# Bias beside the weights, a place of its own for each step, and C rows read back from DRAM, in a two-layer kernel with a selective scan

### What is the reference?

```
# layer 0
xn = layernorm(x)
s  = attention(xn)                      # 512 x 512 scores, diagonal masked
g  = silu(top-2-of-8 experts(xn))       # dense: 128 -> 256 -> 128 for all 8 experts
x  = x + s * g
# layer 1
xn = layernorm(x)
h  = rmsnorm(xn) ; xi, z = split(h @ in_proj.T)      # 2 x 256 channels
xi = silu(causal_conv4(xi) + conv_b)
dt, B, C = split(xi @ x_proj.T)                      # 8, 16 and 16 rows of 512
delta = softplus(dt @ dt_proj.T + dt_proj_b)
state[n] = state[n] * exp(delta * A[n]) + delta * B[n] * xi    # n = 0..15, along the tokens
y = sum_n state[n] * C[n] + xi * D
s = (y * silu(z)) @ out_proj.T + xn
e = argmax(xn @ centroids.T)            # one of 8 experts for each token
g = silu(alpha * (xn + relu(layernorm(xn)*gamma[e]+beta[e]) @ W1[e].T + b1[e]) @ W2[e].T + b2[e]) + ...)
x = x + s * g
```

### What does the change do?

Four things are changed together. (1) The first bias of the routed experts lies in four more columns beside each expert's weights, comes in the same DMA, and is added by ScalarE as the bias operand of four ReLUs of 128x128 in place of one of 128x512; its preparation with beta is done with 32 products of one column. (2) The 16 C rows of a batch are copied to SBUF, written to DRAM, and each is read back with a broadcast over 128 partitions into one of three buffers. (3) Every step has a place for each batch (a map for ten pairs of group and batch, the same fraction otherwise), in place of rounds with slots, and the statistics of the two norms have buffers of their own. (4) Two steps of VectorE move to ScalarE: the first of the convolution, and the scaling of the attention output; the products of the latter are split into four steps.

```diff
+C_BUFS = 3
-    ("F", "c", 0, -0.0500, -11.6209, -4, -3, -2, 0),
+    ("S", "c", 0, 0.03417, 7, 1, -3, None),
+WARP = {
+    ("A", 0): ((0.0000, -2.7977), (0.3093, -2.1820), (0.4139, -1.8207), (0.7644, -1.8157), (0.8304, -1.3726), (1.0000, -1.1946)),
+    ("A", 1): ((0.0000, -0.9910), (0.0967, -0.6689), (0.2507, -0.3546), (0.7904, -0.1369), (1.4488, 0.0629), (1.4598, 0.1554)),
...
+    ("C", 6): ((0.0000, 7.0004), (0.2184, 7.1261), (0.7330, 7.9878), (0.7922, 9.9445), (1.0375, 10.1721)),
+}
+PLACES = sorted((place(r[0], b, r[3]), k, b) for k, r in enumerate(ROWS) for b in range(NB if r[0] != "P" else 1))
...
-        hs = sb("hs", [128, 2, H1])
+        hs = sb("hs", [128, 2, H1 + HC])
-        Cs = sb("Cs", [128, 2, T])
+        Cs = sb("Cs", [128, C_BUFS, T])
...
# SyncE
+                elif g == "S" and name == "c":
+                    if k == 0:
+                        sp.wait_ge(sig["c_out"], b.of(16, 16))
+                    r = b.of(NS, k)
+                    since(sp, sig["P"], NH * (r - C_BUFS + 1))
+                    sp.dma_start(Cs[:, r % C_BUFS], c_dram[par, k:k + 1].broadcast_to([128, T])).then_inc(c_ld[r % C_BUFS], 16)
+                elif g == "H" and name == "cw":
+                    sp.wait_ge(sig["c_rows"], b.of(1, 1))
+                    sp.dma_start(c_dram[par], bc_rows[NS:2 * NS]).then_inc(sig["c_out"], 16)
...
# TensorE
                     for c in range(HC):
-                        r = w[:, c * 128:(c + 1) * 128]
-                        mm(r, b1p[:, c * 128:(c + 1) * 128], sel_b[:, bass.ds(e, 1)].broadcast_to([96, 128]),
-                           start=True, stop=False)
-                        last = mm(r, w1s[:, i % 2, c * 128:(c + 1) * 128], xsT[:, i // 4 % 2, i % 4 * 128:(i % 4 + 1) * 128],
-                                  start=False, stop=True)
+                        last = mm(w[:, c * 128:(c + 1) * 128], w1s[:, i % 2, c * 128:(c + 1) * 128],
+                                  xsT[:, i // 4 % 2, i % 4 * 128:(i % 4 + 1) * 128], start=True, stop=True)
...
-                elif name == "c":
-                    if i == 0:
-                        pe.wait_ge(sig["bc3"], b.of(1, 1))
-                    mm(w[:], row_of(NS + i), bc3[:, par], start=True, stop=True).then_inc(ready[g], 1)
...
# ScalarE
-                    go(hsT[:, i % 2], w[:], ACT.Relu).then_inc(fr, 1)
+                    for c in range(HC):
+                        last = go(hsT[:, i % 2, c * 128:(c + 1) * 128], w[:, c * 128:(c + 1) * 128], ACT.Relu,
+                                  bias=w1s[:, i % 2, H1 + c:H1 + c + 1])
+                    last.then_inc(fr, 1)
-                elif name == "c":
-                    since(act, sig["P"], b.of(STEPS, NH * (i - 1)))
-                    go(Cs[:, i % 2], w[:], ACT.Copy).then_inc(fr, 1)
+                    go(bc_rows, w[0:2 * NS], ACT.Copy).then_inc(sig["c_rows"], 1)
+                    go(cv[:, i], w[:], ACT.Identity, scale=W["conv_w"][:, k:k + 1], bias=W["conv_b"][:, i:i + 1]
+                       ).then_inc(sig["cv_a"], 1)
+                        last = go(s_tok[:, t], w[:, t * 128:(t + 1) * 128], ACT.Copy, scale=rs[:, t:t + 1])
# VectorE
-                    lk[g](V.tensor_scalar(cv[:, i], w[:], cw[:, k:k + 1], W["conv_b"][:, i:i + 1], ALU.mult, ALU.add))
-                    V.tensor_tensor(s_tok, tiles(w[:]), rs[:].unsqueeze(2).broadcast_to([128, NT, D]), ALU.mult
-                                    ).then_inc(fr, 1)
# GpSimd
                 if h == 0:
-                    emptied(pool, "F", ("c", n), b)
+                    r = b.of(NS, n)
+                    pool.wait_ge(c_ld[r % C_BUFS], 16 * (r // C_BUFS + 1))
```

More of the change, by code:

```diff
@@ L12 @@
+import math
 from contextlib import ExitStack
@@ L58 @@
 ROWS = [
[133 rows of a table removed]
-]
-PLACES = sorted((max(0.0, r[3]), k) for k, r in enumerate(ROWS))
-ORDER = [(ROWS[k][0], ROWS[k][1:3]) for _, k in PLACES]
-RAMP = [(ROWS[k][0], ROWS[k][1:3]) for _, k in sorted((r[4], k) for k, r in enumerate(ROWS))]
-LATER = {e: {(r[0], r[1:3]): r[col] for r in ROWS} for e, col in (("act", 5), ("dve", 6), ("pool", 7))}
-def order_of(it):
-    return RAMP if it.reg is None and it.plus < 0 else ORDER
-assert ORDER.index(("A", ("gT", 0))) < ORDER.index(("A", ("s", NT - 1)))
-NO_BANK = {("A", k) for k in ("xin", "ln0", "gate", "silu")} | {
-    ("H", k) for k in ("keep", "fetch", "ln1", "u", "ln", "du", "put")} | {("C", "xr"), ("C", "y")} | {
-    ("F", k) for k in ("w", "ld", "st", "get", "ft", "silu")}
@@ L210 @@
-AHEAD = {"A": 2, "H": 1, "F": 0, "C": -1}
-def groups_of(it):
-    return "".join(g for g in "AHFC" if 0 <= it + AHEAD[g] < NB)
-def slots(groups, engine):
-    out = [[] for _ in range(STEPS)]
-    for t, k in PLACES:
-        g, s = ROWS[k][0], ROWS[k][1:3]
-        if g in groups:
-            late = 0 if engine == "pe" else LATER[engine][g, s]
-            out[max(0, min(STEPS - 1, int(t * STEPS) + late))].append((g, s))
-    return out
-JOBS = {g: [s for gg, s in ORDER if gg == g and (g, s[0]) not in NO_BANK] for g in "AHFC"}
@@ L229 @@
-BANK = {(r[0], r[1:3]): r[8] for r in ROWS if r[8] is not None}
-SPARE = 3
-assert BANK["C", ("op", 0)] < SPARE - 1 and all(BANK["F", x] < SPARE - 1 for x in JOBS["F"])
-assert all([j for j in ORDER if BANK.get(j) == k][-1][0] != "C" for k in range(BANKS))
-IN_BANK = {g: [[s for s in JOBS[g] if BANK[g, s] == k] for k in range(BANKS)] for g in "AHFC"}
-LINKS = {("dve", "A"): 32, ("dve", "H"): 48, ("pool", "A"): 2, ("pool", "H"): 8}
[260 rows of a table added]
+]
+WARP = {
[10 rows of a table added]
+}
+AHEAD = {"A": 2, "H": 1, "S": 0, "F": 0, "C": -1, "P": 0}
@@ new lines, with place @@
+LAG = {"pe": None, "sp": None, "act": 4, "dve": 5, "pool": 6}
+SPARE = 3
+def place(g, b, x):
+    points = WARP.get((g, b))
+    if points is None:
+        return x + (b - AHEAD[g])
+    k = 0
+    while k + 2 < len(points) and x > points[k + 1][0]:
+        k += 1
+    (x0, y0), (x1, y1) = points[k], points[k + 1]
+    return y0 + (x - x0) * (y1 - y0) / (x1 - x0)
+PLACES = sorted((place(r[0], b, r[3]), k, b) for k, r in enumerate(ROWS) for b in range(NB if r[0] != "P" else 1))
+ORDER = [(ROWS[k][0], ROWS[k][1:3], b) for _, k, b in PLACES]
@@ new lines, in program, with bank_of @@
+def program(engine):
+    if LAG[engine] is None:
+        return ORDER
+    steps = []
+    for t, k, b in PLACES:
+        r = ROWS[k]
+        late = place(r[0], b, (math.floor(r[3] * STEPS) + r[LAG[engine]]) / STEPS)
+        steps.append((round(late * STEPS, 3), t, k, (r[0], r[1:3], b)))
+    if engine == "dve":
+        steps += [(b * STEPS + i, -9.0, i, ("S", ("scan", i), b)) for b in range(NB) for i in range(STEPS)]
+    return [x[3] for x in sorted(steps)]
+def bank_of(g, step, b):
+    k = BANK[g, step]
+    return k if b - AHEAD[g] < NB - 1 else k % 2
@@ new lines @@
+BANK = {(r[0], r[1:3]): r[7] for r in ROWS if r[7] is not None}
+TAKEN_AT = {("A", ("o", 0)): ("o", NT - 1)}
+READY = {}
+EMPTY = {}
+BEFORE = {}
+LAST_IN = {}
+for _g, _s, _b in ORDER:
+    if (_g, _s) in BANK:
+        READY[_g, _s, _b] = 1 + sum(1 for g, s, b in READY if g == _g)
+    _job = _g, TAKEN_AT.get((_g, _s), _s), _b
+    if _job[:2] in BANK and _job not in EMPTY:
+        _k = bank_of(*_job)
+        EMPTY[_job] = 1 + sum(1 for j in EMPTY if j[0] == _g and bank_of(*j) == _k)
+        BEFORE[_job] = LAST_IN.get(_k)
+        LAST_IN[_k] = _job
@@ L256, in is_ @@
     def is_(self, n):
-        return self.reg is None and self.plus == n
+        return self.n == n
 CONSTS = {
@@ L334, in build @@
         gates = sb("gates", [128, NT, E])
-        gTf = sb("gTf", [E, T])
-        midp = sb("midp", [96, T], BF16)
+        gT_midp = sb("gT_midp", [128, T])
+        gTf = gT_midp[0:E]
+        midp = gT_midp.bitcast(BF16)[0:96, 0:T]
         hid = sb("hid", [128, 4, T])
         acc = sb("acc", [128, NT, D])
+        stats1 = sb("stats1", [128, NT, 6])
+        mv1 = sb("mv1", [128, NT, 2])
+        ve1 = sb("ve1", [128, NT])
+        rstd1 = sb("rstd1", [128, NT])
         q2 = sb("q2", [128, NT])
@@ L383, in build @@
         loads = {k: sem("load_" + k) for k in ("small", "ffn0", "mamba", "ffn1")}
-        ready = {g: sem("ready" + g) for g in "AHFC"}
-        free = {g: [sem(f"free{g}{k}") for k in range(BANKS)] for g in "AHFC"}
-        chain = {k: sem("chain_%s_%s" % k) for k in LINKS}
-        prep_act, prep_pe, prep_dve, prep_own, prep_memset = (sem("prep_" + k) for k in ("act", "pe", "dve", "own", "memset"))
+        ready = {g: sem("ready" + g) for g in "AHSFC"}
+        free = {g: [sem(f"free{g}{k}") for k in range(BANKS)] for g in "AHSFC"}
+        chain = {(e, g): sem("chain_%s_%s" % (e, g)) for e in ("dve", "pool") for g in "AH"}
+        prep_act, prep_pe, prep_dve, prep_own = (sem("prep_" + k) for k in ("act", "pe", "dve", "own"))
         sig = {n: sem(n) for n in (
-            "x_in", "stats", "mean0", "rstd0", "xn0", "smax", "g_in", "g_exp", "gates", "gT", "hot",
[1 row of a table removed]
```

(258 more changed lines are left out.)

434 lines of the change are left out of this document (147 added, 287 removed), and 400 rows, old and new, of tables (ROWS, WARP, sig).

### What did one profiled run look like?

One profiled execution on the slowest core, in us unless ns is written; L12 is line 12 of the kernel. 1 busy time (PEld: TensorE's weight loads), 2 busy tenths in 40 slices (PEclk: granted clock), 3 DMA queues, 4 the chain that ended last, 5 costly groups with the idle time before them and its releaser, 6 DMA issues.

```text
span 1080.4 us, 16900 instructions
## 1 busy us (share of the span) xinstructions
PE 925.1 (86%) x5056; PEld 619.7 (57%) x5056; DVE 850.3 (79%) x1635; ACT 598.3 (55%) x1107; POOL 562.2 (52%) x501
## 2 busy tenths in 40 slices
PE   5979879997799959997799959998799957894994
PEld 3644556765566635765567636765467735552671
DVE  4245767899878988799878889799888896988974
ACT  3324536567465746567465656567465654655551
POOL 0010105548464675548564584548654586668654
PEclk9988889999899989999699989999699988887997
DMA  8100001111111121111101121111201121102211
GB/s 275 41 20 1 20 30 40 47 40 56 59 39 48 42 64 39 57 40 57 59 31 47 37 79 40 51 37 58 67 30 48 35 71 59 54 30 69 78 64 30
DMA packets 60856, 56.52 MB, mean 52 GB/s; under 512 B 6290, under 2 KB 47746, under 8 KB 60258
## 3 DMA queue, kind: packets, MB, share of 16 engines
q1 hardware_dynamic: 58722, 51.25, 14.3%
q0 software_dynamic: 2048, 4.20, 1.2%
HBM read 19.58 MB, written 12.78 MB: 30 GB/s over the span
## 4 chain that ended last, share of the span: by engine, by line
PE 59%; DVE 20%; issue 8%; POOL 5%; ACT 5%; DMA 2%; SPq 1%; DVEq 0%; POOLq 0%; ACTq 0%
PE work L699 9%; PE work L705 9%; PE work L738 7%; PE yacc L772 6%; DVE st L1218 6%; PE work L747 5%; PE work L628 3%; DVE acc L1103 3%; PE work L649 2%; POOL st L1393 2%; PE work L613 2%; PE work L736 2%; PE b_row L763 2%; DVE b_row L1211 2%; PE work L676 1%
## 5 line engine op out<-in xcount | busy, mean ns | idle before, releaser
L1393 POOL TENSOR_TENSOR st<-st,Cs 128x512 f32<-128x512 f32 x249 | 319.3, 1287 | 317.8 <-DVE st L1218 241.0
L855 ACT ACTIVATE dA<-delta,Aneg 128x512 f32<-128x512 f32 x256 | 178.3, 712 | 11.3 <-DVE st L1218 11.0
L772 PE MATMUL yacc<-st,w_ident 128*128 128x512 f32 x256 | 144.1, 647 | 28.1 <-POOL st L1393 20.0
L1218 DVE TENSOR_TENSOR_SCAN st<-dA,dbu 128x512 f32<-128x512 f32 x128 | 154.9, 1210 | 4.3 <-ACT dA L855 3.8
L1218 DVE TENSOR_TENSOR_SCAN st<-dA,b_row 128x512 f32<-128x512 f32 x123 | 148.9, 1211 | 2.2 <-POOL y L1400 1.5
L705 PEld LDWEIGHTS work<-w_w2a,hid 128*128 128x128 f32 x1024 | 123.3, 194 | 29.9 <-issue 15.2
L738 PE MATMUL work<-xsT,hs 128*128 128x128 f32 x704 | 136.9, 318 | 0.0
L855 ACT ACTIVATE hid<-work,w_b1a 128x512 f32<-128x512 f32 x128 | 87.8, 686 | 84.4 <-PE work L699 84.4
L1400 POOL TENSOR_TENSOR y<-y,st 128x512 f32<-128x512 f32 x105 | 133.5, 1272 | 0.6
L699 PE MATMUL work<-xnT,w_w1a 128*128 128x512 f32 x256 | 128.8, 604 | 5.3 <-DVEq L1108 2.3
L705 PE MATMUL work<-w_w2a,hid 128*128 128x128 f32 x1024 | 128.1, 279 | 0.4 <-DVEq L1108 0.4
(11 more groups left out here) (200 smaller groups left out, 1404.0 us busy)
## 6 DMA issues: line engine op xcount, KB each, us to landing
hs<-w_w1f SPq DMA_DIRECT2D x88, 256.0 KB, 2.3
xs_in<-xs_dram SPq DMA_DIRECT2D x16, 256.0 KB
ys_dram<-ys SPq DMA_DIRECT2D x16, 256.0 KB, 2.4
x_in<-in_x_dram SPq DMA_DIRECT2D x8, 256.0 KB, 2.8
w_w1f<-in_w1f_dram SPq DMA_DIRECT2D x1, 2048.0 KB, 8.2
w_w2f<-in_w2f_dram SPq DMA_DIRECT2D x1, 2048.0 KB, 12.7
kept_dram<-x_tok SPq DMA_DIRECT2D x8, 256.0 KB, 2.5
xr<-kept_dram SPq DMA_DIRECT2D x8, 256.0 KB
```

What stands on the lines that cost most here:

```text
L772: mm(yacc[:], ident[:], state(s), start=False, stop=(n == NS - 1)).then_inc(sig["y_sum0"], 1)
L855: return nc.scalar.activation(out, in_, func, **k)
L1218: V.tensor_tensor_scan(state(s), dA[:, s % DECAYS], (dbu0, rows_bank(n, b))[h][:], 0.0, ALU.mult, ALU.add).then_inc(sig["scan"], 1)
L1393: G.tensor_tensor(state(s), state(s), Cs[:, n % 2], ALU.mult).then_inc(sig["P"], 1)
```

### How long did it take before?

| | before |
|---|---|
| time, median of 3 | 1081.34 us |
| profiled execution: its time / its span | 1082.32 / 1080.4 us |
| TensorE busy | 925.1 us (86%), 5056 matmuls |
| VectorE busy | 850.3 us (79%) |
| ScalarE busy | 598.3 us (55%) |
| GpSimd busy | 562.2 us (52%) |
| mean granted clock of TensorE | 0.925 of full speed |
| chain that ended last, by engine | PE 59%, DVE 20%, issue 8%, POOL 5%, ACT 5%, DMA 2% |
| mean busy share of the DMA engines in mid-kernel | 0.14 to 0.16 |
| one read of 256 KB of weights (x88), issue to landing | 2.3 us |
| VectorE, first step of the convolution, L1137, 128x512 x16 | 807 ns each |
| VectorE, attention output times 1/sum, L1113, 128x512 x8 | 692 ns each |
| ScalarE, 128x128 copy scaled by a column (L855, hx) | 391 ns each |
| first / last product of the second half's output, L1231 | at 285.4 / 1069.2 us |

### What happened to the run time?

Change in run time: -5.7%.

The changed kernel takes 1018.19 us (median of four runs, 1013.65 to 1025.09) against 1081.32 us: a ratio of 0.9426, 95% interval 0.9379 to 0.9473, or 63 us less. The forecast was 989 us, within 950 to 1035.

The account below looks back on a forecast made before the run. TensorE was taken to bound the kernel before, VectorE after. Seven periods 10 us shorter give 70 us, ramp and tail 22: 1081 - 70 - 22 = 989 us, 8 times in 10 between 950 and 1035.

Parts of the forecast that it names:

- 133 us off TensorE: Whole kernel: bias products (81.3 us) and spreading of C (51.5 us) leave TensorE, 16.6 us a batch, leaving about 85.
- the freed time is a gain wherever it falls: Mid-kernel period: TensorE's 102 busy us drop by 16.6 a batch, taken as shortening the period to 102 us.
- VectorE becomes the limit: Mid-kernel period: VectorE loses 2.3 us a batch, keeps about 92 us and bounds the kernel, with TensorE at about 90.
- The period: Mid-kernel: 102 us a period, 10 less than 112; seven periods give 70 us.
- 10 us of idle time: Mid-kernel period: VectorE can't be full, since the limiting engine before idled for 10 us of a period.
- Ramp and tail: Start and end of the kernel: places of their own cut both, together by 22 us.
- a falling clock in mid-kernel: Mid-kernel: TensorE's granted clock 0.86 against 0.92 would make its 85 us a period about 90.
- ScalarE's ReLUs: Each batch: 44 small ReLUs at 274 ns replace 11 at 595, adding about 5.5 us to ScalarE.
- The rival, SyncE's order,: SyncE's in-order queue: C reads behind expert-tile waits stall GpSimd, 12 us a batch, about 1090 us; chance of slower 0.03.

### Why was the prediction right in its size and wrong in its cause?

The time was 1018 us where 989 was forecast. That it gets faster, and roughly by how much, was right. The cause that carried the sum was not: 133 us taken off TensorE, turned into time wherever they were freed.

**The main cause is the order of the steps, made for the two new data paths.** With the bias beside the weights and C read back from DRAM, but the old rounds and slots, the kernel took 1092.7 us, 1.0% more than before. The same two data paths with the new places (and the steps that go with them) took 1018.2: 74 us, more than the whole gain, lie in that part. It doesn't carry the gain without them either, as far as was tried: the new places with both kinds of product back on TensorE took 1153.8 us, but there the PSUM banks weren't tuned again for the spreads of C. Within the new order one property could be shown to matter: VectorE no longer stands still between a norm's statistics and its application. With that wait put back (and the second norm's statistics two slots later) the changed kernel took 1068.5 us, 50 us more. The step isn't worth that alone: taken for the second norm into the old rounds it made the kernel 0.7% slower. So the 50 us are what the new order loses when that link is broken, not an addend. Of the two steps that moved from VectorE to ScalarE, the convolution's is worth nothing that can be measured: with it put back the kernel took 1020.1 us. How the rest of the 74 us divides over the places stays open; they were changed together. The clock has a part in it that wasn't isolated: for the same 4624 products TensorE was busy for 890.0 us at a granted clock of 0.886 in the old order, for 886.9 at 0.885 with the norms' wait put back, and for 864.0 at 0.910 in the changed kernel.

**"133 us off TensorE" failed.** It summed the rows of pipelined products. From start to start a routed tile took 1.34 us with its four bias products and 0.89 without, 0.11 us for each product and not 0.231, and a spread of C 0.22 us, not 0.41: about 67 us in all, half of the forecast. TensorE's busy time fell by 61 us, and in the first five periods from 100.9 to 94.2 us a period and not to 85. The Trainium skill says in "Perfetto Trace Analysis", Identifying the Most-Contended Engine, that the busy share of matmuls isn't a good measure of how close a kernel is to the hardware's peak, because matmuls are pipelined. That they are pipelined this trace shows, with rows of 0.22 us that start 0.06 us ahead of the next. As time, moving the bias gave 10 us in the old order, and putting its products back cost 12 in the new one.

**That the freed time is a gain wherever it falls failed with it.** The C reads alone (with SyncE's own steps placed later) made the old kernel 1.1% slower, although they took 51.5 us of rows from TensorE and 76 us from ScalarE. GpSimd no longer paused for copies, and eight of VectorE's additions over SBUF operands met it: 696 ns each became 2,472 (median). VectorE was busy for 17.5 us more with unchanged work, and TensorE's granted clock was 0.893 for 0.925; what share each has in the 13 us is open. The C part pays, if at all, only with an order made for it; its worth in the new order alone wasn't isolated, since with the spreads put back there without retuning their PSUM banks the kernel took 1153.8 us.

**"VectorE becomes the limit" was half right.** The chain of waits went from TensorE 59% and VectorE 20% to 36% and 39%, and both are busy for 94 of 103.9 us. But 12.4 us more busy time on VectorE, with 10 less on ScalarE, changed nothing, while 34 us more of its waits for GpSimd's roots came with 50 us more time. When its steps come counted for more here than how much work they are. Its load was also mis-sized, 94.4 us a period and not 92: the forecast started from one stretch of 94 where five periods have 95.0, and the second norm's application now runs beside GpSimd's products, 733 ns each for 344.

**The period and its ends.** 102 us was forecast and 103.9 came: 56 us gained in place of 70. That this is so near is partly luck. The forecast put 10 us of idle time on top of VectorE's 92, since TensorE had idled for 10 before; VectorE itself had idled for 17 of 112. The changed kernel has 9.5 us. In the old order with both data paths changed it is 16 (97.0 busy of 113.1), so the 10 us were what the new places made possible, and the forecast had no term for them. Ramp and tail were put at 22 us and gave 9. In the ramp the granted clock fell to 0.52 between 60 and 120 us, where TensorE ran 123 products with waits between them (before: 218 products, 0.86). The forecast had a falling clock in mid-kernel (0.86 for 0.92), and in the first five periods it stayed at 0.95 to 0.98.

**ScalarE's ReLUs** were taken at 274 ns and took 367: 352 of them are 100.0 us, and 93 ns more each is 4.1 us a batch. The row that would have told it has a bias operand: 686 ns for a 128x512 ReLU with one, 595 without. The Trainium skill says in "ScalarE: Activation LUTs", What ACT_TABLE_LOAD costs, that each operand of one value a partition adds about 93 ns; the 93 ns between 274 and 367 agree, as do the 786 ns of the convolution step, with scale and bias, against 594. What this costs in time wasn't isolated: the one run with 47.6 us less of ReLUs had the bias products back on TensorE as well, and took 12 us more.

**The rival, SyncE's order,** didn't come about in the changed kernel: a C read lands 3.6 us after its issue, not 2.3, and GpSimd waits for none. In the old order with both data paths changed GpSimd did wait for reads, 27 us in 17 waits counted from the end of each scan, but the copies they replace had cost 41 us so counted. TensorE's waits for the experts' weights, which SyncE also fetches, rose from 2.9 to 12.5 us there; that is about 10 us of waits, against the 74 us, and their worth wasn't isolated. The rival's own sum was a little off: 12 us in each of eight batches on 989 are 1085 us, not 1090, and a C row lasts 7.0 us at a period of 112 (6.5 at 103.9), not 6.

### What carries over to other kernels?

Take what TensorE products cost from the timeline, from the start of a whole tile to the start of what follows it, and not from the durations in their rows, nor from the gap behind one product alone: here the rows say 0.23 us, the gap 0.06, and the tile 0.11. Work taken off a full engine may need a new order of the steps before it pays: one of the two changes gave 10 us in the old order, both together made it 1% slower, and with a new order they are part of a 6% gain. Where an engine takes its steps in a fixed order, look for the engine that waits between two of its own steps for another engine's small result, but test the change in the kernel at hand: a step that is worth 50 us in one order can be worth nothing in another.

### What did the runs show of the hardware?

Some VectorE operations whose operands are all in SBUF are held up by whole GpSimd operations: a 128x512 addition of 696 ns took up to 3,103 ns, and a 128x128 scaling of 344 ns up to 1,418. The addition began inside GpSimd's run of three and ended 0.56 us after the last of them, so it lost also to one that began after it. The scans, which read a PSUM operand, stayed at 1,194 to 1,222 ns in every run. The Trainium skill has it in "SBUF — State Buffer", SBUF: two separate sides: the port pair that both engines share is an exclusive lock for a whole instruction, for VectorE's operations with two SBUF inputs (against a GpSimd operation that reads SBUF) or in a mode that uses both ports. The traces agree with it on the addition and the scans. They show what it can cost in a schedule: 13.6 us for 32 small scalings that met GpSimd's products after a small move. So an idle stretch of GpSimd can be what keeps such an operation short, and filling it moves time from one engine to the other.
